# A fused graph, attention and expert layer on one core: another result ring, another order of result scatters and loads, register-held slots in the edge sums, another count for an expert's last block

### Which function is being tuned?

```python
xn = _layernorm(x, axis=-1)
x = x + gnn(xn, W, b, src, dst) + mix(xn[None], wq, bq, wk, bk, wv, bv, wo, bo)[0]
x = x + ffn(_layernorm(x, axis=-1)[None], gate_w, gate_b, w1, b1, w2, b2)[0]
# gnn: Wh = x @ W + b; mean of Wh[src] over the edges of each destination
summed = segment_sum(Wh[edge_src], edge_dst, num_segments=N_NODES)
h = summed / maximum(deg, 1.0)[:, None]
# mix: linear attention, elu(x) + 1 on queries and keys
out = (q @ kv) / (q . k_sum + 1e-06);  return out @ wo + bo
# ffn: each token goes to its best expert, which keeps its first C tokens
C = max(1, ceil(1.25 * T / E))          # 977 for T = 6250, E = 8
pos = (cumsum(one_hot, axis=0) * one_hot).sum(-1) - 1
kept = pos < C
hmid = relu(buf[e] @ w1[e] + b1[e]);  ybuf = hmid @ w2[e] + b2[e]
y_tok = ybuf[idx, min(pos, C - 1)] * (prb * kept)[:, None]
```

### What does the change do?

- The ring of results of the late jobs grows from four buffers to 28 and lies where the gather ring is; a late job's result waits until all row scatters are done.
- Of the 44 kept results, 8 are sent before the row scatters that are left once the gathers have ended, 6 between the second to last and the last row scatter, and 30 after it.
- In a tile's step, SP asks for the weights ahead of the rows; after the last tile it asks for the bias ahead of the weights.
- The slots of the gather ring and of the one-hot ring in `add` are element offsets held in two registers that are stepped by a constant and a modulus, in place of expressions of counters; the two counters begin one higher, and an increment of a semaphore between two waits is dropped.
- For the planning, an expert's rows count up to 1024 in place of 977, so an expert that has been given 1024 rows or more has a full eighth block; the rows that are kept are the same.

```diff
@@ -66,11 +66,12 @@
 PLANNED = J0 + LEAD
 KEPT = J0 + LEAD - 2
 JB = 4
+SENT = (8, 14)
 TICKS_OF = (8, 7, 5, 5, 4, 4, 4, 3, 2, 2, 2, 2, 2)
 TICK0 = [sum(TICKS_OF[:t]) for t in range(len(TICKS_OF) + 1)]
 ATT = len(TICKS_OF)
 assert TICK0[-1] == NT + 1 and ATT > T0 + 1
-FB = 4
+FB = RING
 PB = 8
 GW = D + NX
 BIG = 1.0e6
@@ -128,6 +129,7 @@
 
         shared = sb("shared", [P, FIRST * G * D + NT * DX])
         x0 = FIRST * G * D
+        got_of = [shared[:, 0:RING * D].bitcast(F16)[:, j * 2 * D:(RING - G + j + 1) * 2 * D] for j in range(G)]
         gathered = shared[:, 0:RING * D].bitcast(F16).rearrange("p (s d) -> p s d", d=2 * D)
         xall = shared[:, x0:x0 + NT * DX].rearrange("p (t d) -> p t d", d=DX)
         at = [RING * D]
@@ -146,7 +148,7 @@
         st, xjt = cols[:, 0:D], cols[:, D:2 * D]
         hs = part_of(F).rearrange("p (c n) -> p c n", c=FC)
         y = part_of(2 * D).rearrange("p (a d) -> p a d", a=2)
-        fin = part_of(FB * D).rearrange("p (a d) -> p a d", a=FB)
+        fin = shared[:, 0:FB * D].rearrange("p (a d) -> p a d", a=FB)
         b2r = part_of(D)
         qr, qe, qf, qn = part_of(D), part_of(D), part_of(D), part_of(D)
         ss = part_of(2 * D)
@@ -201,6 +203,7 @@
         ends = sb("ends", [1, 3, NT], I32)
         idx = sb("idx", [P, IDX], I32)
         onehot = sb("onehot", [P, OQ, G, P], F16)
+        one_of = [onehot[:, :, :, :].rearrange("p a b c -> p (a b c)")[:, j * P:(OQ * G - G + j + 1) * P] for j in range(G)]
         sel_f = onehot[:, :, :, :].rearrange("p a b c -> p (a b c)").bitcast(F32)
         tile_iota = sb("tile_iota", [P, P])
         mv = sel_f[:, 0:2 * NT].rearrange("p (t a) -> p t a", a=2)
@@ -437,10 +440,10 @@
 
                 if not isinstance(t, int) or 1 <= t <= NT:
                     store_x1(t - 1, isinstance(t, int) and t == NT)
+                if weights:
+                    load_weights(t - T0 + 1, weights == "first")
                 if rows:
                     load_rows(t - T0 + 2, t * 16 - 16, rows == "first")
-                if weights:
-                    load_weights(t - T0 + 1, weights == "first")
                 if bias:
                     load_bias(t - T0, bias == "first")
                 if big:
@@ -465,11 +468,11 @@
             n = sp.value_load(tail_n, min_val=LEAD, max_val=NX * JOBS)
             with sp.Fori(0, n - 2) as i:
                 load_rows(i + (J0 + 2), 16 * NT + 16)
+                load_bias(i + J0)
                 load_weights(i + (J0 + 1))
-                load_bias(i + J0)
             end = sp.value_load(last_job, min_val=J0, max_val=J0 + NX * JOBS)
+            load_bias(n + (J0 - 2))
             load_weights(end)
-            load_bias(n + (J0 - 2))
             load_bias(end)
             sp.wait_ge(S["fin_sc"], end * 16 + 32)
             hold(sp, "sp_hold")
@@ -618,10 +621,15 @@
                     for q in range(BODY):
                         gather(i, q, tile, tend)
                 report(RQ - 1, turns * TRIPS * 16 * G)
-                with g.Fori(g.snap(tile), NT) as t:
+                for j in range(SENT[0]):
+                    send_kept(j)
+                with g.Fori(g.snap(tile), NT - 1) as t:
                     event(t)
 
-            for j in range(KEPT):
+            for j in range(SENT[0], SENT[1]):
+                send_kept(j)
+            event(NT - 1)
+            for j in range(SENT[1], KEPT):
                 send_kept(j)
             g.wait_ge(S["tail_ok"], 1)
             end = g.value_load(last_job, min_val=J0 + LEAD - 1, max_val=J0 + NX * JOBS)
@@ -912,20 +920,26 @@
             pe.sem_inc(S["slots"], FIRST)
             pe.sem_inc(S["oh_slots"], OQ - 1)
 
-            with pe.register("held") as at_r, pe.register("pair") as pair_r, pe.register("now") as now_r, pe.register("last") as last_r:
-                pe.reg_mov(at_r, 0)
-                pe.reg_mov(pair_r, 1)
+            with pe.register("held") as at_r, pe.register("pair") as pair_r, pe.register("now") as now_r, pe.register("last") as last_r, \
+                 pe.register("one") as one_r, pe.register("got") as got_r:
+                pe.reg_mov(at_r, 1)
+                pe.reg_mov(pair_r, 2)
+                pe.reg_mov(one_r, 0)
 
                 def load_span(t):
                     return pe.value_load(words[0:1, bass.ds(t, 1)], min_val=1, max_val=EQ * NT * PACK)
 
                 def add(f, final):
-                    n = pe.snap(pair_r)
-                    pe.wait_ge(S["relayed"], f + 1)
-                    pe.sem_inc(S["pe_hold"], 1)
-                    pe.wait_ge(S["oh_ready"], n + 1)
+                    pe.wait_ge(S["relayed"], f)
+                    pe.reg_add(got_r, got_r, G * 2 * D)
+                    pe.reg_alu(got_r, got_r, RING * 2 * D, ALU.python_mod)
+                    pe.wait_ge(S["oh_ready"], pair_r)
+                    pe.reg_add(one_r, one_r, G * P)
+                    pe.reg_alu(one_r, one_r, OQ * G * P, ALU.python_mod)
+                    got = pe.snap(got_r, min_val=0, max_val=(RING - G) * 2 * D)
+                    one = pe.snap(one_r, min_val=0, max_val=(OQ - 1) * G * P)
                     for j in range(G):
-                        m = pe.matmul(pA[:, :], onehot[:, n % OQ, j, :], gathered[:, (f % RQ) * G + j, :], start=False,
+                        m = pe.matmul(pA[:, :], one_of[j][:, bass.ds(one, P)], got_of[j][:, bass.ds(got, 2 * D)], start=False,
                                       stop=final and j == G - 1)
                         if j == 0:
                             m.then_inc(S["oh_slots"], 1)
@@ -936,12 +950,13 @@
                 def sum_start(w):
 
                     lo = pe.snap(w // PACK)
-                    pe.reg_mov(now_r, lo)
-                    pe.reg_mov(last_r, lo + w % PACK - 1)
+                    pe.reg_mov(now_r, lo + 1)
+                    pe.reg_mov(last_r, lo + w % PACK)
+                    pe.reg_mov(got_r, (lo + (RQ - 1)) % RQ * (G * 2 * D))
                     at_ = pe.snap(at_r)
-                    with pe.If(at_ < lo):
-                        with pe.Fori(at_, lo) as f:
-                            pe.wait_ge(S["relayed"], f + 1)
+                    with pe.If(at_ < lo + 1):
+                        with pe.Fori(at_, lo + 1) as f:
+                            pe.wait_ge(S["relayed"], f)
                             pe.sem_inc(S["slots"], 1)
                         pe.sem_inc(S["pe_hold"], 1)
 
@@ -1544,7 +1559,7 @@
                 def plan(j, least=float(P)):
 
                     k = part("plan_c", j)
-                    k(v.scalar_tensor_tensor(pend[0:1, 0, :], pX[0:1, GW + NX:GW + 2 * NX], float(CAP), first_row[0:1, :], ALU.min, ALU.add))
+                    k(v.scalar_tensor_tensor(pend[0:1, 0, :], pX[0:1, GW + NX:GW + 2 * NX], float(SLOTS), first_row[0:1, :], ALU.min, ALU.add))
                     k(v.scalar_tensor_tensor(pend[0:1, 0, :], next_tile_[0:1, :], float(-P), pend[0:1, 0, :], ALU.mult, ALU.add))
                     k(v.scalar_tensor_tensor(pend[0:1, 1, :], pend[0:1, 0, :], least, next_tile_[0:1, :], ALU.is_ge, ALU.mult))
                     k(v.tensor_reduce(pout[0:1, 0:1], pend[0:1, 1, :], AX, ALU.max))
@@ -1564,6 +1579,8 @@
                     v.wait_ge(S["y_sb"], j + 1)
                     v.sem_inc(S["dve_hold"], 1)
                     if r is not None:
+                        v.wait_ge(S["scat_done"], 16 * NT + 16)
+                        v.sem_inc(S["dve_hold"], 1)
                         v.wait_ge(S["fin_free"], j + 1)
                         v.sem_inc(S["dve_hold"], 1)
                     k.mark(v.tensor_scalar(mask, y1, 0.0, 0.0, ALU.mult, ALU.is_equal))
@@ -1657,7 +1674,7 @@
 
                 c.wait()
                 v.wait_ge(S["plan_c"], PLANNED * K["plan_c"])
-                c(v.scalar_tensor_tensor(lg[0:1, 0, :], pX[0:1, GW + NX:GW + 2 * NX], float(CAP), first_row[0:1, :], ALU.min, ALU.add))
+                c(v.scalar_tensor_tensor(lg[0:1, 0, :], pX[0:1, GW + NX:GW + 2 * NX], float(SLOTS), first_row[0:1, :], ALU.min, ALU.add))
                 c(v.scalar_tensor_tensor(lg[0:1, 0, :], next_tile_[0:1, :], float(-P), lg[0:1, 0, :], ALU.mult, ALU.add))
                 c(v.tensor_scalar(lg[0:1, 0, :], lg[0:1, 0, :], 1.0 / P, (P - 1) / (2.0 * P), ALU.mult, ALU.add))
                 c(v.tensor_scalar(lg[0:1, 0, :], lg[0:1, 0, :], MAGIC, None, ALU.add))
```

### Where does the old version spend its time?

One profiled execution on the slowest core, in us unless ns is written; L12 is line 12 of the kernel. 1 busy time (PEld: TensorE's weight loads), 2 busy tenths in 40 slices (PEclk: granted clock), 3 DMA queues, 4 the chain that ended last, 5 costly groups with the idle time before them and its releaser, 6 DMA issues.

```text
span 1429.7 us, 33109 instructions
## 1 busy us (share of the span) xinstructions
PE 1118.5 (78%) x5801; PEld 788.8 (55%) x5802; DVE 828.1 (58%) x2795; ACT 554.1 (39%) x1433; POOL 920.5 (64%) x967
## 2 busy tenths in 40 slices
PE   3769876857767877888768778787888888888996
PEld 2456543534444445666545555565655665666885
DVE  6754432746757666667545555565666666666343
ACT  4822221322323223434334334443454454455342
POOL 4746776777777776767667676666766657622741
PEclk9579996979979889999989999999999999999998
DMA  7593334444545455645455555555554655644762
GB/s 221 193 294 104 104 104 128 121 137 125 148 138 157 145 152 166 191 136 170 151 167 148 165 177 170 159 177 164 180 175 156 204 166 171 203 143 136 237 213 89
DMA packets 143365, 231.72 MB, mean 162 GB/s; under 512 B 29824, under 2 KB 87329, under 8 KB 143248
## 3 DMA queue, kind: packets, MB, share of 16 engines
q0 software_dynamic: 42896, 115.65, 27.2%
q1 hardware_dynamic: 99118, 114.27, 25.6%
q10 hardware_dynamic: 1234, 0.66, 0.2%
HBM read 197.40 MB, written 35.08 MB: 163 GB/s over the span
## 4 chain that ended last, share of the span: by engine, by line
issue 25%; PE 22%; POOL 22%; DVE 13%; DMA 6%; ACT 3%; DVEq 3%; POOLq 3%; SPq 1%; ACTq 0%; PEldq 0%
POOL shared L597 18%; PE pA L928 6%; PE pH L1058 4%; DMA shared<-table,idx 4%; PE pY L1049 3%; POOL out_dram L544 3%; DVE shared L1429 3%; PE pQ L972 2%; PE pT L980 2%; DMA shared<-in_L_ffn_w_dram 1%; PE pD L986 1%; DVEq L1377 1%; PE pX L1026 1%; DVE shared L1435 1%; PE pH L908 1%
## 5 line engine op out<-in xcount | busy, mean ns | idle before, releaser
L597 POOL DMA_INDIRECT shared<-table,idx x784 | 767.2, 979 | 329.7 <-issue 286.2
L928 PE MATMUL pA<-shared,onehot 128*128 x976 | 284.3, 403 | 144.1 <-POOLq L577 81.2
L928 PEld LDWEIGHTS pA<-shared,onehot 128*128 x976 | 92.2, 99 | 321.8 <-issue 245.8
L1369 DVE TENSOR_TENSOR onehot<-tile_iota,dst_t 128x512 f32 x244 | 160.4, 695 | 104.3 <-PE pA L928 66.1
L1049 PE MATMUL pY<-w2s,shared 128*128 x864 | 207.3, 394 | 13.5 <-issue 9.3
L1058 PE MATMUL pH<-shared 128*128 128x128 f32 x1728 | 202.8, 275 | 5.5 <-DMA shared<-in_L_ffn_w_dram 5.4
L1058 PEld LDWEIGHTS pH<-shared 128*128 128x128 f32 x1728 | 201.3, 192 | 10.0 <-DMA shared<-in_L_ffn_w_dram 7.4
L1049 PEld LDWEIGHTS pY<-w2s,shared 128*128 128x128 f32 x864 | 164.9, 196 | 39.8 <-issue 18.0
L779 ACT ACTIVATE shared<-pH,b1s 128x128 f32<-128x128 f32 x432 | 122.1, 372 | 78.5 <-PE pH L1058 68.3
L714 ACT ACTIVATE shared<-pA 128x256 f32<-128x256 f32 (+1 forms) x49 | 20.7, 423 | 251.9 <-PE pA L928 251.9
L1411 DVE TENSOR_SCALAR tile_iota<-tile_iota 128x128 f32<-128x128 f32 x48 | 12.9, 269 | 181.6 <-PE pA L928 162.5
(11 more groups left out here) (251 smaller groups left out, 1644.1 us busy)
## 6 DMA issues: line engine op xcount, KB each, us to landing
shared<-in_L_ffn_w_dram SPq DMA_DIRECT2D x108, 512.0 KB
shared<-table,idx POOLq DMA_INDIRECT x784
w2s<-in_L_ffn_w_dram SPq DMA_DIRECT2D x8, 1024.0 KB, 7.0
rows<-rows_sb SPq DMA_DIRECT2D x7, 1040.0 KB, 14.7
shared<-rows SPq DMA_DIRECT2D x54, 130.0 KB
shared<-in_L_ffn_b_dram SPq DMA_DIRECT2D x54, 128.0 KB
shared<-in_x_dram SPq DMA_DIRECT2D x12, 512.0 KB, 8.3
table<-w2s SPq DMA_DIRECT2D x12, 512.0 KB, 3.8
```

Source lines behind the costliest of these rows:

```text
L597: g.indirect_dma_start(gathered[:, s * G + j, :], None, table[:, :], bass.IndirectOffsetOnAxis(ap=idx[:, q * G + j:q * G + j + 1], axis=0) ...
L928: m = pe.matmul(pA[:, :], onehot[:, n % OQ, j, :], gathered[:, (f % RQ) * G + j, :], start=False, stop=final and j == G - 1)
L1369: v.tensor_tensor(onehot[:, n % OQ, :, :], tile_iota[:, :].rearrange("p (a n) -> p a n", a=1).broadcast_to([P, G, P]), dst_t[:, bass.ds(ch ...
```

### How long did it take before?

| | |
|---|---|
| Time, median of 3 runs | 1432.51 us (1428.54 to 1433.97) |
| Profiled execution: time, span | 1431.63 us, 1429.7 us |
| Mean granted TensorE clock | 0.912 |
| PE busy | 1118.5 us (78%) |
| POOL busy | 920.5 us (64%) |
| DVE busy | 828.1 us (58%) |
| ACT busy | 554.1 us (39%) |
| Chain that ended last | issue 25%, PE 22%, POOL 22%, DVE 13%, DMA 6% |

### What was expected?

The prediction took POOL to bound the middle and PE to set the pace between 1100 and 1300 us and after the last tile. Its terms, 17 + 15 + 6 + 2 = 40 us, gave 1393 us, range 1370 to 1420 us.

### Did it help?

The edit saved 2.9% of the run time.

The changed kernel takes 1389.32 us (median of 4 runs, 1385.54 to 1391.69); the kernel before took 1430.53 us beside it (4 runs). The ratio is 0.9714, with a 95% interval of 0.967 to 0.9757: 41 us or 2.9% less. The profiled execution took 1385.54 us, with a span of 1383.7 us.

What follows compares the result with a forecast made beforehand.

Steps and rivals of the forecast that it cites:

- two expert blocks fewer: After the last tile: two experts with 1024 rows or more save a 7.5 us block each, 15 us, bounds 0 to 30.
- the ring and scatters in the tail: In the tail: wider result ring, earlier scatters and earlier loads win only PE's idle time, 6.6 us of 50; 6 us taken.
- slots held in registers: In the last tiles: 0.3 us off each of 55 groups of sums on PE, 17 us, bounds 5 and 28.
- asking for weights earlier: In the tiles' steps: weights asked for earlier add perhaps 2 us.
- called POOL the pace: Middle of the kernel: POOL busy 140.8 us of 200 between 500 and 700 us; nothing in the change shortens a gather.
- The way to the other side: No 1024-row expert, no register saving, eight early scatters delay the last row scatters about 10 us: 1443 us; slower given 0.04.

### Why the sum was right and two of its terms were not

The forecast was 1393 us (1370 to 1420); the kernel takes 1389.3 us, 41.2 us less than before. It was a sum of four terms, 17 + 15 + 6 + 2 us. Two of them came out near their size when these parts were taken out of the changed kernel: two expert blocks fewer (15 us), and the ring and scatters in the tail (6 us). The other two were wrong in opposite directions: 17 us for slots held in registers, which are worth nothing, and 2 us for asking for weights earlier, which is worth 18.5 to 34 us. That the sum came out is luck in good part.

**The main cause of the gain is the order of SP's requests, which the forecast gave 2 us.** With the order alone on the kernel before, the time was 1410.9 us against 1429.4 us, 18.5 us less; with the old order put back into the changed kernel it was 1423.4 us, 34.0 us more. Before, a tile's step asked for an expert block's weights behind its rows, and the request for the rows waits until POOL's scatter of a finished tile's rows has landed. Between 500 and 1060 us SP stood 93.6 us at that wait, and 2.9 us at the wait for room in the weights' buffer; with the weights first it stood 65.8 us at the latter. The failing step was to put "perhaps 2 us" on this term from no row; PE's direct wait for weights, 5.4 us over the whole kernel before, would have been too low a bound as well. With the order alone, PE's wait for groups that POOL has gathered fell from 40.7 to 18.6 us between 500 and 1060 us. Over the tiles 14 to 32 (of 49, counted from 0), POOL's idle time before its transfers fell from 111.0 to 86.9 us, with about as many transfers of the same length, and PE's busy time fell by 8.2 us, at a granted clock of 0.97 in place of 0.92. The likely link is that PE runs blocks and sums one after the other, so a late block delays the sums behind it, slots of the ring that POOL gathers into come free late, and POOL gathers late. No run shows that link: the profile names the wait for a slot for 4.0 us before and 2.6 us with the order alone, and gives no cause for most of POOL's idle time. The gain lies between tile 14 and tile 32, where the forecast called POOL the pace, took the gaps between its transfers as given and expected next to nothing.

How much of it is the wait itself: with the weights first but held at the same row scatter, the changed kernel took 1401.3 us, 11.9 us more. SP then stood at that wait even longer than with the old order put back (111.7 us against 88.6 us between 500 and 1060 us), and 22 of the 34 us were won all the same. So the time that SP stands there is not the price of the old order. The 22 us include 3.3 us for the order after the last tile; what the rest is stays open. One candidate, read from a trace, is SP's own time for the rows' request: 1.93 us from a landed scatter to the weights' transfer at one block.

**The register-held slots were forecast at 17 us and are worth nothing.** Alone they made the kernel 0.34% slower (1.0014 to 1.0054), and the changed kernel without them took 1390.2 us, 0.9 us more. The forecast saw 0.69 us of idle time between two groups of a tile's sums, took 0.3 us off for each group, and counted 55 groups, three to a tile, though three groups have only two such gaps. The gaps did shrink, to 0.43 and 0.36 us. But gaps of 0.69 and 0.58 us appeared before and behind the zero matmul with which a tile's sums begin, where PE had gone on almost without a stop. Over the 15 tiles from 32 to 47 the mean was 15.4 us a tile before and after, and there the forecast had put this gain. The step that failed was to take a saving per group without asking what register work comes with each tile. What makes the new gaps stays open: a kernel that worked out the gather slot without its modulus at the tile's start still had gaps of 0.52 and 0.52 us there and took 1389.9 us. The shorter gaps need not come from the registers alone either: the same edit drops an increment of a semaphore between two waits, and no run parts the two.

**The last block was forecast at 15 us and is worth 12.5 to 15.4 us.** 52 blocks are run in place of 54, as the forecast had guessed (two experts with 1024 rows or more, which it could read from no row); that the count was right is luck. With the old count put back alone the kernel took 1404.8 us, 7.7 us more for each block; the forecast had 7.5 us, the distance of the last two blocks. The price of a block held because PE sets the pace after the last tile, so a block less is a block's time less.

**The result ring and the earlier scatters were forecast, with the earlier loads after the last tile, at 6 us.** Without ring and scatters the changed kernel took 1394.1 us, 4.8 us more, and with the scatters alone put back to the end 1395.0 us; both are of the size forecast, and neither is sure beyond the noise.

**The way to the other side was real, and the order of requests shut it off.** The forecast named as its strongest rival that the eight result scatters placed ahead of the last row scatters hold these up by about 10 us. With ring and scatters alone on the kernel before, that is what happened: 1440.1 us, 10.7 us slower, a row scatter right behind the eight results, weights asked for behind it, and PE idle for 5.25 us. The Trainium skill, in PSUM — Partial Sum Buffer, section "Engine vs sequencer instructions", calls the GpSimd queue strict FIFO; the trace agrees, since that row scatter started at 1279.45 us, when the last of the results, begun at 1278.16 us, was done. In the changed kernel the weights for that block are asked for at 1239.8 us, ahead of the row scatter at 1245.4 us and not behind it, and the last tile begins 15.2 us after the one before it (1241.3 to 1256.5 us), like the others. With the old order put back into it, PE stood idle for 8.12 us before a block in the last tile.

So the parts do not add up one by one: the four alone on the kernel before make +4.1 - 18.5 - 12.5 + 10.7 = -16.2 us, and together they make -41.2 us. Of the difference of 25 us, 8.5 us is the delay of the last tile with ring and scatters alone (23.7 us behind the tile ahead of it, in place of 15.2 us), which the new order takes away. Where the rest comes from is not shown, and a part of it may be noise, since each of these times is sure to 3 to 6 us only.

### What carries over to other kernels?

Look at what an in-order queue of requests stands at before it asks for what the critical engine needs next: a wait that belongs to one load delays all loads behind it, and its price can show up as a wait for something else (here PE's wait for gathered groups fell by 22 us, its direct wait for weights by 2.6 us in the same stretch). The critical engine's direct wait for the load (5.4 us over the whole kernel) is no bound for such a term. The queue's own wait (93.6 us here) tells where to look, but not what is to be won: with the weights first and the wait kept, most of the gain was kept too. And take a part out of the whole as well as trying it alone: the earlier result scatters with the wider ring cost 10.7 us alone, and taking both out of the whole did not make it faster (+4.8 us).

### What did the runs show of the hardware that was not expected?

In the kernel with ring and scatters alone on the kernel before, PE was nearly idle from 1282 to 1288 us. Busy time by stretch there (start:end, us, PE, PEld, DVE, ACT, POOL, PEclk, DMA share, GB/s):

```profile
1282.00:1288.00 6.00, 0.74 (x4) 0.34 (x3) 4.44 (x23) 2.18 (x3) 0.98 (x1) 0.91 0.53 171
1288.00:1292.00 4.00, 4.00 (x19) 4.00 (x20) 2.25 (x10) 0.73 (x2) 0.98 (x1) 0.50 0.54 179
1288.00:1300.00 12.00, 11.01 (x53) 8.61 (x54) 3.83 (x14) 5.40 (x16) 0.98 (x1) 0.76 0.51 158
```

The granted clock was 0.50 from 1288 to 1292 us, right behind the idle time, the lower of its two levels (1 is 2.4 GHz, 0.5 is 1.2 GHz), and 0.76 over the 12 us, a mean of the two. The 32 matmuls of a block took 6.68 us in place of 3.73 us, so a wait of 5.25 us cost about 3 us more behind it. The trace agrees with what the Trainium skill says in TensorE: Matmul & The Clock Gate, section "Part 1: The HAM clock gate (the "warmup" mystery)", that an idle array falls back to 1.2 GHz, the lower of its two levels.

The register work of PE's own instruction stream seems to have been hidden behind its matmuls at one place and not at another: in one tile of each trace, the old expressions left 0.69 us between two groups and almost nothing around the zero matmul, the new ones 0.43 and 0.36 us between groups and 0.69 and 0.58 us around it.
